# Another order for the rounds of the last stage in a two-layer graph kernel

### Which function is being tuned?

```python
def reference(x, adj, W1, b1, W2, b2, weight, bias):
    # layer 0: x 64x128x64, adj 64x128x128
    e_k = exp(-10 * (adj[..., None] - 0.1 * arange(150)) ** 2)
    h   = ssp(e_k @ W1 + b1)                 # ssp(v) = softplus(v) - log 2
    w_l = ssp(h @ W2 + b2)
    x   = layernorm(x + sum(x[:, :, None, :] * w_l, axis=2))
    # layer 1
    L   = I - d[:, None] * adj * d[None, :]  # d = (row sums of adj) ** -0.5
    T   = [I, L, 2 L T1 - T0, 2 L T2 - T1]
    res = einsum('kbnm,bmc->kbnc', T, x)
    return layernorm(x + einsum('kbnc,kco->bno', res, weight) + bias)
```

### What does the change do?

On all four engines operations of the round are put in another order, and four groups instead of two are divided ahead of the tail.

- TensorE: `transpose_x1(g + 2)` comes ahead of the second `weigh`, not behind `product1(g)`.
- ScalarE: `copy_terms(2g + 2)` comes ahead of `root2`; `copy_x1t(g + 2)` comes behind `squares1`, not last.
- VectorE: `variance2(g - 2)` stands behind `take_s2(g)`, in place of `variance2(g - 1)` at the end of the round; `scale1` comes ahead of `take_s1`; in the last round VectorE does `by_degree` and `add_bias` of group 6.
- GpSimd: `by_degree` and `add_bias` come ahead of `divide_columns`, which handles group g + 4, not g + 2.

```diff
+EARLY = 4
 # ScalarE
+                    if g + 1 < GROUPS:
+                        copy_terms(2 * g + 2)
                     if g >= 2:
                         root2(g - 2)
-                    if g + 1 < GROUPS:
-                        copy_terms(2 * g + 2)
                     if g + 3 < GROUPS:
                         squares1(g + 3)
+                    if g + 2 < GROUPS:
+                        copy_x1t(g + 2)
                     if g + 3 < GROUPS:
                         root1(g + 3)
...
                     if g >= 1:
                         squares2(g - 1)
-                    if g + 2 < GROUPS:
-                        copy_x1t(g + 2)
 # TensorE
                     if g >= 1:
                         product0(g - 1)
+                    if g + 2 < GROUPS:
+                        transpose_x1(g + 2)
                     if terms:
                         weigh(terms + 1, 0)
                         weigh(terms + 1, 1)
                     else:
                         awake(2)
                     product1(g)
-                    if g + 2 < GROUPS:
-                        transpose_x1(g + 2)
 # VectorE
                     take_s2(g)
+                    if g >= 2:
+                        variance2(g - 2)
...
                     if g >= 1:
                         take_result(g - 1)
+                    if g == GROUPS - 1:
+                        by_degree(g - 1)
+                        add_bias(g - 1)
                     if g + 3 < GROUPS:
                         variance1(g + 3)
+                        scale1(g + 3)
                     take_s1(g)
-                    if g + 3 < GROUPS:
-                        scale1(g + 3)
-                    if g >= 1:
-                        variance2(g - 1)
                 take_result(GROUPS - 1)
                 by_degree(GROUPS - 1)
+                variance2(GROUPS - 2)
                 take_result(GROUPS)
 # GpSimd, ahead of the tail
-            for g in range(2):
+            for g in range(EARLY):
                 divide_columns(g)
 # GpSimd, in the round
-                    if first and g + 2 < GROUPS:
-                        divide_columns(g + 2)
-                    if g >= 1:
+                    if 1 <= g < GROUPS - 1:
                         by_degree(g - 1)
                         add_bias(g - 1)
+                    if first and g + EARLY < GROUPS:
+                        divide_columns(g + EARLY)
```

### What does the profiler show before the change?

One profiled execution on the slowest core, in us unless ns is written; L12 is line 12 of the kernel. 1 busy time (PEld: TensorE's weight loads), 2 busy tenths in 40 slices (PEclk: granted clock), 3 DMA queues, 4 the chain that ended last, 5 costly groups with the idle time before them and its releaser, 6 DMA issues.

```text
span 306.2 us, 6845 instructions
## 1 busy us (share of the span) xinstructions
PE 259.2 (85%) x2535; PEld 119.5 (39%) x2542; DVE 201.7 (66%) x592; ACT 224.1 (73%) x273; POOL 164.3 (54%) x219
## 2 busy tenths in 40 slices
PE   6998878797978999999969999986786787797970
PEld 3762212221212333333113333324455676675750
DVE  4809778759997287255485699876646666783354
ACT  3348949487999999999996999955576777444522
POOL 6224768786878767771069920000304657887541
PEclk9569979597999999999997999996999999999996
DMA  6600578956693371297310000000000001111113
GB/s 219 211 2 26 150 83 124 82 116 93 116 93 97 96 149 20 54 153 56 92 49 2 0 2 0 1 3 0 3 0 2 2 2 36 36 36 36 37 40 74
DMA packets 24746, 18.35 MB, mean 60 GB/s; under 512 B 19814, under 2 KB 21302, under 8 KB 24710
## 3 DMA queue, kind: packets, MB, share of 16 engines
q1 hardware_dynamic: 21430, 11.35, 19.9%
q0 software_dynamic: 2928, 6.00, 11.4%
q10 hardware_dynamic: 352, 0.53, 0.5%
HBM read 13.76 MB, written 2.10 MB: 52 GB/s over the span
## 4 chain that ended last, share of the span: by engine, by line
PE 38%; POOL 24%; issue 12%; ACT 11%; DVE 11%; DMA 3%; ACTq 0%; POOLq 0%; DVEq 0%
PE Z L664 29%; POOL V L1600 12%; PE PM L664 8%; ACT V L543 3%; DVE PR L1329 2%; POOL junk L1645 2%; POOL SRT L1661 2%; POOL LT L1608 2%; ACT h L483 2%; DMA V<-in_vx,idx 1%; ACT t L479 1%; DMA V<-in_vx 1%; DVE junk L1368 1%; DVE vs L1386 1%; POOL SRT L1653 1%
## 5 line engine op out<-in xcount | busy, mean ns | idle before, releaser
L1600 POOL DMA_INDIRECT V<-in_vx,idx x61 | 62.5, 1024 | 26.7 <-issue 17.2
L1329 DVE SCALAR_TENSOR_TENSOR PR<-y,PR 128x128 f32<-128x128 f32 (+5 forms) x83 | 52.3, 639 | 31.7 <-ACT y L489 30.4
L664 PE MATMUL Z<-e,cw 64*64 64x512 f32 x352 | 51.5, 658 | 1.2 <-ACT t L479 1.2
L489 ACT ACTIVATE y<-Z 128x1024 f32<-128x1024 f32 x44 | 45.4, 1032 | 9.7 <-PE Z L664 9.7
L473 ACT ACTIVATE e<-Z 128x1024 f32<-128x1024 f32 x44 | 45.1, 1025 | 9.8 <-PE Z L664 9.8
L664 PE MATMUL Z<-h,cw 64*64 64x512 f32 x352 | 50.0, 639 | 0.0
L479 ACT ACTIVATE t<-Z 128x1024 f32<-128x1024 f32 x44 | 45.4, 1032 | 4.9 <-PE Z L664 4.8
L483 ACT ACTIVATE h<-t 128x1024 f32<-128x1024 f32 x44 | 46.8, 1063 | 0.1
L1645 POOL TENSOR_TENSOR junk<-junk,X 128x512 f32<-128x512 f32 x7 | 8.9, 1272 | 61.9 <-DVE junk L1368 61.9
L664 PE MATMUL Z<-PT,cq 99*128 99x512 bf16 x88 | 28.1, 402 | 6.5 <-DVE PT L1077 6.3
L1053 DVE MAX8 SRT<-V 128x8 f32<-128x128 f32 x93 | 21.6, 276 | 13.0 <-DMA V<-in_vx,idx 12.9
(11 more groups left out here) (201 smaller groups left out, 414.2 us busy)
## 6 DMA issues: line engine op xcount, KB each, us to landing
LT<-in_at SPq DMA_DIRECT2D x8, 512.0 KB, 5.2
PR<-in_at SPq DMA_DIRECT2D x8, 256.0 KB, 5.4
X<-V SPq DMA_DIRECT2D x122, 16.0 KB
out_y<-X SPq DMA_DIRECT2D x7, 256.0 KB, 2.6
V<-in_vx,idx POOLq DMA_INDIRECT x61, 5.3
cw<-in_c_w ACTq DMA_DIRECT2D x1, 417.5 KB, 3.8
cq<-in_c_q SPq DMA_DIRECT2D x1, 288.0 KB, 4.5
cl<-in_c_l SPq DMA_DIRECT2D x1, 288.0 KB, 3.0
```

What stands on the lines that cost most here:

```text
L489: nc.scalar.activation(y[:, k, :], z[:, :], ACT.Exp).then_inc(S["s_y"], 1)
L664: return nc.tensor.matmul(o, w, r, start=start, stop=stop)
L1329: ins = V_.scalar_tensor_tensor(dst, src, 1.0, dst, ALU.add, ALU.mult)
L1600: G.indirect_dma_start(V[:, a, :], None, vx_r, bass.IndirectOffsetOnAxis(ap=idx[:, a - FIX:a - FIX + 1], axis=0))\
```

### How long did it take before?

| what | value |
|---|---|
| time, median of 3 runs | 306.22 us (305.95 to 306.60) |
| profiled execution, its own time | 307.99 us |
| profiled execution, span | 306.2 us |
| TensorE (PE) busy | 259.2 us, 85% |
| ScalarE (ACT) busy | 224.1 us, 73% |
| VectorE (DVE) busy | 201.7 us, 66% |
| GpSimd (POOL) busy | 164.3 us, 54% |
| chain that ended last | PE 38%, POOL 24%, issue 12%, ACT 11%, DVE 11% |

### What was expected?

The prediction took a 9.66 us closed chain through GpSimd and the second norm to bound the loop; savings of 2.0 + 0.9 + 2.8 + 0.8 = 6.5 us gave 299.7, likeliest 299.8, range 296.8 to 303.6 us.

### Faster or slower?

New time over old: 0.9939, so faster.

The changed kernel takes 304.69 us (median of 20 runs) where the kernel before takes 306.41 in the same comparison (20 runs): a ratio of 0.9939, 95% interval 0.9913 to 0.9965, so 1.9 us less (1.1 to 2.7). The medians are over all executions; the ratio leaves out four slow ones of the changed kernel, among them one of 1264.16 us. The forecast was 299.8 us with a range from 296.8 to 303.6: the way was right, the size less than a third.

What follows compares the result with a forecast made beforehand.

Steps and rivals of the forecast that it cites:

- What bounded the rounds before: Rounds from 249 to 269 us: one closed chain through GpSimd, second squares and second variance sets a 9.66 us pace.
- 1.0 us less in each of two rounds: The two loop rounds that had the full closed chain: each gets 1.0 us shorter, 2.0 in the sum.
- a pace of 8.65 us set by GpSimd: Same two rounds: times_x, a wait of about 2.1, by_degree, add_bias and division remain on GpSimd, together 8.65 us.
- The two rounds before them: The two loop rounds ahead of those with the full chain: 0.9 us less together.
- The round behind them: The round after the full-chain rounds: its division and TensorE's wait for x1 go, about 2.8 us less.
- TensorE's wait for the copied x1: In the round after the full-chain rounds: 1.83 us of waiting goes, as turn and copy come a round earlier.
- The end: After the loop's rounds: VectorE no longer idles for the squares but takes over by_degree and add_bias; 0.8 us less.
- the idle 1.55 us of VectorE: At the end: VectorE's 1.55 us of waiting for the squares before taking the last results goes.
- the two divisions moved ahead of the tail cost nothing: Ahead of the last 80 us: the two divisions moved there fall where GpSimd idles, at no cost.
- one way to a slower kernel: Scaling ahead of take_s1 and product0 stretches five rounds by 1.7 us each, giving 308.2 us; slower had chance 0.08.

### Why was the prediction right in direction and wrong in size?

The change takes 1.9 us off 306.4 where 6.5 had been forecast. What it gains comes from taking the second layer norm out of the closed chain of waits that set the rounds. The main cause that it gains no more is a second closed chain, of which the forecast knew nothing: in rounds 3 and 4 (a round is counted from one start of product2 to the next) the first layer norm, mostly on VectorE, runs in a circle of 9.3 us, hardly shorter than the 9.66 of the chain that was broken. Three of its VectorE steps are stretched by GpSimd's work beside them, and the change itself put one step more into it and moved GpSimd's division beside the scaling. Of the 4.6 us missing, 1.3 belong to these two rounds, 1.2 to the end of the kernel, 0.7 to round 5, and some 1.5 are not settled.

**What bounded the rounds before** was read rightly: times_x, finish, division, by_degree and add_bias on GpSimd, then the second squares on ScalarE, variance2 and add_counts on VectorE, 9.66 us around. With the second variance read a round later and the division last, this circle is gone. These two moves, with copy_terms moved ahead and four groups divided early, and without the rest of the change, brought the six rounds from product2(1) to product2(7) from 52.29 to 47.66 us.

**The step that failed: "1.0 us less in each of two rounds", from a pace of 8.65 us set by GpSimd.** That circle exists: when scale1 alone was put back behind take_s1, it took over, at 8.70 us. That this is so near to 8.65 is partly luck. The forecast took add_bias at 1.81 us, its length beside the scaling, and it took 1.26; it took GpSimd's wait behind times_x at 2.1 us, and that was 2.6, as the centring on VectorE took 1.21 us beside finish. But in the changed kernel this circle doesn't come last. The circle through scale1, take_s1, add_counts, times_x, centre, squares, variance1 and root takes 9.3 us, and the two rounds gained 0.36 us each: 0.7 instead of 2.0. I had compared the new order only with the busy time of TensorE and GpSimd, and did not follow the first norm around.

**What makes that circle long.** Beside GpSimd's division the scaling of x1 takes 1.49 us and without one 0.69; the 128x8 product before it takes 1.03 us beside add_bias and 0.17 by itself; the centring takes 1.38 beside finish and 0.69 without. In the kernel before, the scaling stood beside add_bias, started first and kept its 0.69 us; the change put the division there. With the four divisions of the loop cut to one column each, rounds 3 and 4 fell from 9.3 to 8.5 us, the whole of it the scaling's 0.8. With scale1 back behind take_s1 they fell to 8.7 us, as take_s1 then runs while VectorE waits for the root; over rounds 2 to 4 this is 1.3 us, which the change gives away. What the stretched 128x8 product and centring cost was not tried by itself.

**The two rounds before them**, forecast 0.9 us together without a working, gave 0.85. That is luck: 8.56 became 7.09, and 8.49 became 9.11, a loss.

**The round behind them**, forecast 2.8 us, gave 2.1 in three variants of the changed kernel whose clock stayed up there (9.33 to 7.22 us). TensorE's wait for the copied x1, which the forecast put at 1.83 us, is worth little of it: with x1's turn and copy left where they were, the round took 7.62 us. In the changed kernel's own profile it gave only 0.56, as the granted clock fell to 0.50, the 1.2 GHz level, for some 3 us, after TensorE had been busy 1.77 us in 3.00. The mean granted clock of every execution is on record: five of the twenty, this one among them, have 0.921 or 0.922 and took 305.6 to 307.5 us; nine have 0.931 to 0.938, and eight of these took 302.7 to 304.3. Where the clock was low in them is not recorded.

**The end**, forecast 0.8 us shorter, is 0.36 us longer, 12.97 us after 12.61. by_degree and add_bias of group 6 went to VectorE ahead of take_s1, so product0(7) waits 0.81 us. With both put back on GpSimd, the stretch took 12.56 us, still only 0.05 less than before: the idle 1.55 us of VectorE that the forecast saw go had not been worth 0.8.

**The sum by rows**, with round 5 at the clock that stayed up, is 0.72 + 0.85 + 2.11 + 0.04 - 0.36 = 3.4 us for the tail. Measured are 1.9 (1.1 to 2.7). The rest, about 1.5 us, is not settled. Part can be the uncertainty of the measured gain itself. One candidate besides is the clock, which in this profile cost round 5 1.55 us. The other is the step "the two divisions moved ahead of the tail cost nothing". They lie beside VectorE's small steps on `wu` near 180 us. In the kernel before, two of these steps are

```profile
179.79 0.18 DVE L1192 TENSOR_SCALAR wu<-cl 128x64 f32<-128x64 f32 x1
...
180.02 0.21 DVE L1194 SCALAR_TENSOR_TENSOR wu<-cl 128x64 f32<-128x64 f32 x1
```

and in the changed one, the same two operations (start us, us, engine, line, operation)

```profile
179.71 1.02 DVE L1194 TENSOR_SCALAR wu<-cl 128x64 f32<-128x64 f32 x1
...
180.79 1.05 DVE L1196 SCALAR_TENSOR_TENSOR wu<-cl 128x64 f32<-128x64 f32 x1
```

VectorE thus falls behind there. From the start of the last GpSimd step before the divisions to the first add_counts the kernel before takes 50.04 us (161.44 to 211.48) and the changed one 50.96 (160.52 to 211.48). Of four variants of the changed kernel with the same early divisions one took 50.96 too and three took 49.9 to 50.0, so the cost lies between nothing and 0.9 us and is open; no kernel with the changed loop and without these divisions was run.

The forecast named one way to a slower kernel: scale1 ahead of take_s1 would hold up product0 and stretch five rounds by 1.7 us each. The place is right, the path is not: in rounds 2 to 4 product0 waits for nothing new, and what take_s1 lengthens is the first norm's circle, by 1.3 us over three rounds and not 8.5 over five. Product0 waited for take_s1 only in the last round, 0.81 us.

### What carries over to other kernels?

When a change breaks the closed chain that paces a pipelined loop, list every other chain that closes on itself through the same buffers and in-order lists, with its length, before sizing the gain: the next one may be only 4% shorter, as 9.3 was against 9.66. Sum them with durations that hold when the engines overlap, since moving GpSimd's work moves also which VectorE steps are stretched. In an in-order list, put steps whose input is ready into the gap in which the engine waits for another, as take_s1 in the gap before scale1.

### What did the runs show of the hardware?

- A 128x8 product on VectorE takes 0.17 us by itself and 1.03 us when a GpSimd add of 1.26 us runs beside it; it ends 0.02 us after that add. What it pays is not bounded by its own size.
- Who pays went by who started first: a scaling that started 0.02 us ahead of GpSimd's add kept its 0.69 us while the add took 1.80 in place of 1.26; one that started 0.10 us behind GpSimd's division took 1.49.
- VectorE steps with an input in PSUM (take_s1) and reductions keep their 0.67 to 0.70 us beside the same GpSimd work, so which step falls beside GpSimd is worth choosing.
- The granted clock fell to 0.50 for some 3 us at different places of the same loop. In a round with TensorE busy throughout it cost 1.55 us (8.77 against 7.22); in a round in which TensorE waits for VectorE's chain anyway it cost nothing (9.30 us with it and 9.31 without).
